# Two transformer layers on one core: identity products ahead of a projection, shared blocks released by bank, a weight split and transposes placed later, an input copy between convolution copies

## The diff under test

1. In the loop of the projections, for sequence 1 only, PE waits for all four sigmoids and all four denominators and then issues `keep_busy(20)` into bank 7, ahead of its wait for the projection's operand.
2. Behind the expert loop, the first four blocks of `shared_in(1, ...)` (banks 2 to 5) go ahead of the wait for VectorE's last result copy, the last two behind it, and all of them ahead of the wait on ScalarE's copy.
3. `conv_out(0)` gets a callback: ScalarE makes the two rounded inputs of `modulated(5, ...)` between the rounded and the whole copy of the third convolution block; its two whole copies stay behind `conv_out(0)`.
4. `decay_rates` waits for a semaphore of its own on ScalarE's logarithm rather than for ScalarE's step count of 6.
5. VectorE's `weight_low` of `f2` leaves its place between norm 6 and `modulated1(6, ...)` and runs inside `ffn_hidden(0, ...)`, in `other_sequence(1)`.
6. `transposes(7, ...)` goes behind three token tiles of `ffn_out(0)` rather than two.
7. PE's wait for `hT_whole` of sequence 1 moves from before `ffn_in(1, ...)` to before its third block, the first to write banks 4 and 5.

```diff
@@ -323,7 +323,7 @@
             "wm1_in", "w1_in", "conv_in", "gate_in", "w2_in", "f13_in", "f2_in", "out_out")]
 
         act_step, dve_step, pool_step = sem("act_step"), sem("dve_step"), sem("pool_step")
-        silc_ready = sem("silc_ready")
+        silc_ready, lam_ready = sem("silc_ready"), sem("lam_ready")
         modps_done = sem("modps_done")
         modrow_ready = sem("modrow_ready")
         modT_done = sem("modT_done")
@@ -623,6 +623,10 @@
                     pe.wait_ge(wg_ready, B)
                 preload_x(b, RES_BANKS[b])
                 pe.wait_ge(wg_ready, b + 1)
+                if b:
+                    pe.wait_ge(sig_ready, CT * B)
+                    pe.wait_ge(den_ready, CT * B)
+                    keep_busy(20, bank[7][:, 0:P])
                 pe.wait_ge(yT_ready, CT * (b + 1))
                 project(b, RES_BANKS[b])
             pe.wait_ge(route_in, 32)
@@ -780,9 +784,10 @@
                     pe.nop()
 
 
+            shared_in(1, range(4))
             pe.wait_ge(y_ready, 4 * last_q + 4)
+            shared_in(1, range(4, 2 * SHT))
             pe.wait_ge(xgT_ready, 4 * last_q + 5)
-            shared_in(1, range(2 * SHT))
 
             def choice_sums(t):
 
@@ -904,6 +909,8 @@
                     n = HT * b + pair[-1]
                     if n >= 3:
                         pe.wait_ge(fhid_ready, n - 2)
+                    if n == HT + 2:
+                        pe.wait_ge(hT_whole, CT * 4)
                     waits = {0: [(0, f13_high, CT)] + [(k, hT_ready, CT * (6 + b) + k + 1) for k in range(CT)],
                              1: [(0, f13_low, CT)], 2: [(k, hT_low, CT * (2 + b) + k + 1) for k in range(CT)]}
                     products(*[(bank[2 + 2 * ((HT * b + h) % 3) + up][:, :],
@@ -935,10 +942,9 @@
             pe.wait_ge(gates_ready, 2 * RT * B)
             ffn_in(0, range(HT))
             recur_out(1, (fhid_ready, 6), [OUT_BANKS[t // 2] for t in range(TB)])
-            ffn_out(0, (hT_whole, CT * 3), range(2))
+            ffn_out(0, (hT_whole, CT * 3), range(TB - 1))
             transposes(7, 1, (fhid_ready, HT), (4, 5))
-            ffn_out(0, None, range(2, TB))
-            pe.wait_ge(hT_whole, CT * 4)
+            ffn_out(0, None, range(TB - 1, TB))
             pe.wait_ge(x_done, 4)
             ffn_in(1, range(HT))
             ffn_out(1, (x_done, 5), range(TB), last_done)
@@ -954,7 +960,7 @@
             settle()
             step(act.activation(wneg[:, :], wneg[:, :], ACT.Copy, scale=-1.0))
 
-            def modulated(n, b, layer, sh, sc, banks=(0, 1)):
+            def modulated(n, b, layer, sh, sc, banks=(0, 1), only=None):
 
                 if n in (0, 2, 4):
                     act.wait_ge(modcol_ready, n // 2 + 1)
@@ -962,6 +968,8 @@
 
                     for dst, done in (([xh[:, c, :] for c in range(CT)], hT_ready),
                                       ([xw[:, c, :] for c in range(CT)], hT_whole)):
+                        if only is not None and only is not done:
+                            continue
                         for c in range(CT):
                             if done is hT_ready:
                                 act.wait_ge(normT_done, CT * n + c + 1)
@@ -1180,7 +1188,7 @@
             settle()
             step(act.activation(sp[:, 2, :], sp[:, 0, :], ACT.Exp, scale=-1.0))
             settle()
-            step(act.activation(sp[:, 3, :], sp[:, 2, :], ACT.Ln, bias=1.0))
+            act.activation(sp[:, 3, :], sp[:, 2, :], ACT.Ln, bias=1.0).then_inc(lam_ready, 1)
 
             for i in range(4):
                 act.wait_ge(y_out[i], 16 * last_q + 16)
@@ -1209,7 +1217,7 @@
                             ins = act.activation(v, bank[2 + m][0:n, :], ACT.Silu, bias=par[0:n, P_B1 + m:P_B1 + m + 1])
                         ins.then_inc(done, 1)
 
-            def conv_out(b):
+            def conv_out(b, between=None):
                 if b:
                     act.wait_ge(ix_ready, b)
                     act.wait_ge(gates_done, 5 * b)
@@ -1219,6 +1227,8 @@
                     for v, done in ((hch[0:n, m, :], hc_high), (hc[0:n, m, :], hc_whole)):
                         act.activation(v, bank[(7, 5, 6)[m]][0:n, :], ACT.Identity,
                                        bias=par[0:n, P_CB + m:P_CB + m + 1]).then_inc(done, 1)
+                        if between and m == RT - 1 and done is hc_high:
+                            between()
 
             def gate_sigmoids(b):
                 if b:
@@ -1282,8 +1292,8 @@
             weight_high(gateh, gatew, (gate_in, 16 * RT), gate_high)
             hadamard_copies(range(2, 4))
             weight_high(w2h, w2w, (w2_in, 16), w2_high)
-            conv_out(0)
-            modulated(5, 1, 1, SA, CA)
+            conv_out(0, lambda: modulated(5, 1, 1, SA, CA, only=hT_ready))
+            modulated(5, 1, 1, SA, CA, only=hT_whole)
             recur_hidden(1)
             for k in range(CT):
                 weight_high(f13h[:, k, :], f13w[:, k, :], (f13_in, 16 * 2 * CT), f13_high)
@@ -1765,7 +1775,7 @@
 
 
             def decay_rates():
-                dve.wait_ge(act_step, 6)
+                dve.wait_ge(lam_ready, 1)
                 step(tt(sp[:, 3, :], sp[:, 3, :], sp[:, 1, :], ALU.add))
                 settle()
                 ts_(sp[:, 4, :], sp[:, 3, :], -8.0, None, ALU.mult)
@@ -1965,12 +1975,13 @@
             hadamard_adds(4)
             residual(X2, 0, ga1[:, 0, :], 3, 3, tmp1)
             layer_norm(6, x2)
-            weight_low(f2l, f2w, f2h, (f2_high, 1), f2_low)
             modulated1(6, 0, SB, CB)
             input_low(6)
             gated_input(1)
 
             def other_sequence(h):
+                if h == 1:
+                    weight_low(f2l, f2w, f2h, (f2_high, 1), f2_low)
                 if h == 2:
                     recurrence_inputs(1)
                 if h == 3:
```

## What the kernel has to compute

```python
h = _layernorm(x) * (1 + ca) + sa
x = x + ga * _L0_attn_ref(h, ...)        # RWKV recurrence, then a projection
h = _layernorm(x) * (1 + cb) + sb
x = x + gb * _L0_ffn_ref(h, ...)         # 32 experts, 6 per token, plus a shared expert
h = _layernorm(x) * (1 + ca) + sa        # layer 1 has its own sa .. gb
x = x + ga * _L1_attn_ref(h, ...)        # hidden, dilated convolution, gated linear recurrence, projection
h = _layernorm(x) * (1 + cb) + sb
x = x + gb * _L1_ffn_ref(h, ...)         # silu(h W1) * (h W3), Hadamard transform, W2
```

## Where the time went without the edit

| | |
|---|---|
| median of 3 runs | 456.1 us |
| lowest, highest | 455.63, 461.22 us |
| the profiled execution, its own time | 457.98 us |
| span of the profiled execution (first to last instruction) | 456.2 us |
| mean granted clock of PE over the span | 0.955 |

### Its profile

How to read it: one execution, slowest core, us unless ns; L and a number is a source line. 1 busy time by engine, 2 the same in 40 slices (tenths; PEclk the granted TensorE clock), 3 DMA queues, 4 the chain that set the end, 5 groups by cost and what they waited for, 6 DMA issues and landing times. The chain is left out here.

```text
span 456.2 us, 6195 instructions
## 1 busy us (share of the span) xinstructions
PE 415.4 (91%) x1943; PEld 307.0 (67%) x1944; DVE 296.5 (65%) x711; ACT 204.3 (45%) x363; POOL 128.2 (28%) x137
## 2 busy tenths in 40 slices
PE   6898758987799999999998889999899989989996
PEld 6452337745577777777776637677677767788886
DVE  4899996789544444444444465878585987975542
ACT  2578944423222222222222247373597478712430
POOL 1000001001677777777777500710000000000000
PEclk9989787699799999999999979999999999999999
DMA  8987663592233333333337249911400000000001
GB/s 278 416 346 160 150 159 101 188 425 97 84 101 103 104 103 103 98 105 96 103 103 273 79 134 386 334 46 31 178 0 0 2 0 1 0 1 14 34 0 46
DMA packets 22073, 56.85 MB, mean 125 GB/s; under 512 B 3232, under 2 KB 13218, under 8 KB 21060
## 3 DMA queue, kind: packets, MB, share of 16 engines
q1 hardware_dynamic: 16628, 41.77, 27.0%
q0 software_dynamic: 5424, 14.82, 10.3%
HBM read 46.08 MB, written 10.50 MB: 124 GB/s over the span
## 5 line engine op out<-in xcount | busy, mean ns | idle before, releaser
L712 PE MATMUL bank<-arena,tile_mem 128*128 x224 | 76.7, 466 | 0.0
L1325 POOL DMA_INDIRECT tile_mem<-h_dram,gidx x57 | 56.0, 982 | 53.7 <-DVE gidx L1687 36.6
L1313 POOL TENSOR_TENSOR rstd<-ve,mhalf 128x4 f32<-128x4 f32 x8 | 8.1, 1013 | 202.5 <-DVE ve L1448 202.5
L1332 POOL DMA_INDIRECT y_dram<-norm,didx x56 | 55.3, 988 | 23.6 <-issue 13.4
L1703 DVE TENSOR_TENSOR tile_mem<-tile_mem,bank 128x176 f32<-128x176 f32 x56 | 18.9, 338 | 63.6 <-ACT tile_mem L1137 63.6
L728 PE MATMUL bank<-arena,tile_mem 88*128 x224 | 57.7, 379 | 0.8 <-DVE tile_mem L1698 0.8
L728 PEld LDWEIGHTS bank<-arena,tile_mem 88*128 88x128 f32 x224 | 42.3, 189 | 15.8 <-issue 1.3
L821 PE MATMUL bank<-x_r,f_r 128*128 128x512 f32 x192 | 45.1, 394 | 2.2 <-DVE x_r L1882 2.1
L712 PEld LDWEIGHTS bank<-arena,tile_mem 128*128 128x128 f32 x224 | 38.7, 193 | 12.1 <-issue 0.5
L1132 ACT ACTIVATE tile_mem<-bank 128x256 f32<-128x256 f32 x57 | 21.9, 384 | 50.6 <-PE bank L705 50.6
L1137 ACT ACTIVATE tile_mem<-bank 128x176 f32<-128x176 f32 x56 | 17.8, 317 | 58.8 <-PE bank L712 58.8
(11 more groups left out here) (276 smaller groups left out, 717.7 us busy)
## 6 DMA issues: line engine op xcount, KB each, us to landing
arena<-w_gu SPq DMA_DIRECT2D x3, 2112.0 KB, 13.0
arena<-w_dn SPq DMA_DIRECT2D x4, 1408.0 KB
arena<-w_gu SPq DMA_DIRECT2D x2, 2464.0 KB, 21.1
arena<-y_dram SPq DMA_DIRECT2D x6, 768.0 KB, 8.3
arena<-w_f SPq DMA_DIRECT2D x6, 512.0 KB, 7.7
arena<-w_conv SPq DMA_DIRECT2D x5, 320.0 KB
arena<-wmod SPq DMA_DIRECT2D x3, 512.0 KB, 9.1
arena<-wmod SPq DMA_DIRECT2D x2, 768.0 KB, 10.9
```

The lines of the kernel that those rows point to most:

```text
L712: mm = pe.matmul(bank[2 + r % 2][:, 0:2 * M], xgT[r % 2][:, k * P:(k + 1) * P], gu[:, bass.ds(e[k], 2 * M)], start=(k == 0), stop=(k == CT ...
L1325: pool.indirect_dma_start(out=xg[j % 4], out_offset=None, in_=h2_dram, in_offset=bass.IndirectOffsetOnAxis(ap=gidx[:, j:j + 1].bitcast(U32 ...
L1332: pool.indirect_dma_start(out=y_dram, out_offset=bass.IndirectOffsetOnAxis(ap=didx[:, j:j + 1].bitcast(U32), axis=0), in_=yt[j % 4], in_of ...
```

## On the chip

The kernel now needs 1.3% less time.

| | before | changed |
|---|---|---|
| median of 10 runs each | 457.72 us | 452.23 us |
| lowest, highest | 455.63, 461.77 | 449.63, 455.32 |
| ratio, 95% interval | | 0.9873, [0.9835, 0.9911] |
| profiled execution, its own time | 457.98 | 449.7 |
| its span | 456.2 | 447.9 |

A forecast was written before the change was run, and what follows sets the result against it. PE, busy 91% of the span, was taken as the bound, nearly every stall of it being time. Terms 1.7 + 0.35 + 0.55 + 0 + 1.2 + 1.65 = 5.45 us, from the 456.1 median, gave 450.7; range 448.5 to 454.0.

The forecast's parts named there:

- identity products: Ahead of sequence 1's projection: 20 products in PE's idle time hold the clock; 1.7 us, bounds 0 and 2.5.
- shared blocks: Behind the expert loop: four blocks no longer wait on VectorE's last copy; 0.35 us, bounds below 0 and above 1.23.
- input copy: Layer 1 convolution: ScalarE's modulated inputs start at 322.53 rather than 323.10; 0.55 us, bounds 0 and 0.6.
- logarithm's semaphore: Rates of decay: VectorE waits for ScalarE's logarithm, which is over by then; zero.
- weight split: VectorE's f2 split moves from before the modulation into idle time of the hidden loop; 1.2 us, bounds 0.4 and 1.3.
- last transposes: One more output projection tile goes ahead and covers PE's idle time before them; 1.65 us, bounds 1.2 and 1.7.
- first rival: Clock not held at sequence 1's projection, or the second slow stretch eats the gain; sum 3.75, time 452.4, chance 0.2.
- the one on the slow stretch behind it: Low clock up to 88.5 us: same end keeps 0.8 us of 1.7; earlier end keeps all and up to 0.8 more.
- sign I had named: Shared products start under 0.6 us after the loop's last product; otherwise the loop exit is the bound.
- second rival: VectorE or ScalarE becomes the bound in layer 1; 0.55 + 1.2 shrink to 0.4, time 452.0, chance 0.15.
- third rival: Slow stretches ending at 88 and over the products at 263.85 shorten; 2 us more gain, 448.7, chance 0.1.
- fourth, gathers: Expert loop: gathers collide with weight transfers on all four buffers, 6.2 us more, 456.9; from three stalls on; chance 0.03.

The follow-up runs named there:

- e11: Changed kernel plus identity products behind the one-hot products before the gathers (3 after each of the last four tokens' groups, then 10); median 449.88 us, ratio to before 0.9807.
- e12: e11 plus more identity products: around the transposes of both sequences and around the last tile's down products; median 448.51 us, ratio to before 0.9775.
- e10: Changed kernel with 40 identity products in place of 20; median 455.19 us, ratio to before 0.9924.
- e2: Kernel before plus only the 20 identity products and their two waits; median 457.36 us against 459.08, ratio 0.9943.
- e7: Changed kernel with the input copy back behind both convolution copies; executed once, transposes of norm 5 to norm 6 take 51.47 us.
- e8: Changed kernel with all shared blocks back behind the wait for VectorE's last copy; executed once, PE idles 1.24 us there in place of 1.02.
- e9: Changed kernel with 10 identity products in place of 20; median 450.40 us, ratio to before 0.9815.
- e4: Changed kernel with 40 transposes of the identity in place of the 20 identity products; median 451.93 us, ratio to before 0.9836.
- e5: Changed kernel with the f2 weight split back between norm 6 and the modulation; executed once, norm 6 to projection takes 25.96 us.
- e6: Changed kernel with the last transposes back behind two token tiles; executed once, projection of sequence 1 to the last layer's inputs takes 18.53 us.
- e3: Changed kernel without identity products and with shared blocks in their old place, so only the edits of layer 1; median 454.30 us, ratio to before 0.9883.
- e1: Changed kernel without the 20 identity products and their two waits; median 454.48 us, ratio to before 0.9889.

## Looking back

### Why the prediction was right, and where it was not

The predicted time was 450.7 us with 448.5 to 454.0; measured 452.2, and the change of 5.45 us stands against 5.8 (4.1 to 7.6). The time is 1.5 us off, and so is the base it was taken from: the median of before is 457.7 in ten executions, 456.1 in the three that the forecast had. The terms:

| part | predicted | found |
|---|---|---|
| identity products | 1.7 (0 to 2.5) | in single profiles 4.6 up to the first gather (4.2 to 4.8 over the ten kernels) and 4.6 up to norm 4 (2.1 to 4.7 without e11 and e12); 2.6 (1.3 to 3.9) timed alone |
| shared blocks | 0.35 | 0.0 to 0.2 |
| input copy | 0.55 | 0.57 |
| logarithm's semaphore | 0 | no wait before L1779; not tried alone |
| weight split | 1.2 | 1.37 |
| last transposes | 1.65 | 1.87 |

**The identity products.** Price and place were right: 4.70 us for a reckoned 4.6, in idle time, and the projection at 3.72 us. So was the rejection of the first rival. The step that failed is the one on the slow stretch behind it. I let it end at the same time, or earlier with up to 0.8 us more of gain; in the ten kernels with 20 or 10 products, or transposes in their place, it is 3.4 us long in place of 10.2 and lies ahead of the shared products, which saves 1.6 us more there (6.97 to 5.39), and the rest in the transposes and router products of sequence 1. So the term, 1.7 with a bound of 2.5, was too small for this stage by 2.9. P to G is 43.1 to 43.7 us in all of these and in e10, 47.9 to 48.1 in the three without.

What I did not see at all is that the slow stretches behind move as well. Before, the clock was low from 112.8 to 119.6, 4.2 us into the expert loop; with the products it falls during the one-hot stage (106.3 in the changed kernel), where PE is hardly idle but makes small products, and stays low until 5.7 to 6.4 us after the first tile. That is the stretch that e11 took away, and G to S fell from between 149.4 and 151.4 to 147.1. A second part, 1.3 to 2.0 us, comes with a fall of the clock at the loop's end, at 244 to 254 us, in the changed kernel, e2, e7, e8 and e10, whose G to S is 151.0 to 151.4; the others with the products have 149.4 to 149.7. It comes at the end of PE's wait for a gather there, and the traces tell the kernels apart: in these five one wait is 1.84 to 2.57 us long, in all others the longest is 1.06 to 1.70. (The length alone does not decide it: ahead of the projection 2.82 us of idle time passed in e9 without a fall.) The changed kernel, then e9:

```profile
246.22 0.67 PE L709 MATMUL bank<-con,tile_mem 128*128 128x128 f32 x2 [2.46 <-DMA tile_mem<-h_dram,gidx]
...
247.59 0.44 PE L709 MATMUL bank<-con,tile_mem 128*128 128x128 f32 x2 [1.40 <-DMA tile_mem<-h_dram,gidx]
```

Why the gathers make one long wait here and two shorter ones there is open; no edit explains it. This part is moved rather than lost: e4, e5, e6 and e9 have a stretch of 3.4 us over the shared products in its place (12.1 to 12.2 us for 10.56), the changed kernel, e2, e7 and e10 have none there; only e8 has both. In the changed kernel's profile what G to S lost, 2.5 us, S to 4 gave back.

So in the profiles the identity products are worth 4.6 us, and by the medians about 2: 5.8 less the 3.8 of layer 1 and up to 0.2 of the shared blocks, or the 2.6 of e2. The gap is mostly that the profiled execution is 2.5 us under its kernel's median; which stages were longer in the others is not recorded. The forecast of 1.7 is near the medians' value, but not by its working: the gain up to the gathers was more than twice as large, and slow stretches that its sum did not hold took part of it. That the sum came out to 0.4 us is in part luck.

**The shared blocks.** The sign I had named, a start under 0.6 us after the loop's last product, did not come (1.02 us): as I had said for that case, something other than the copy, taken to be the loop exit, is nearly all of the wait. e8 gives 0.22 us, e3 as little idle time without the edit. So 0.35 was too much, by 0.13 at least.

**The copies** came out to 0.02 us, and the missing slack was there: VectorE's low part waited 0.60 us and its next reader was not late.

**The split.** PE waits for ScalarE's sigmoids now (0.65 us, L1245), as reckoned, and the hidden loop swallowed the split: in the rows above it runs at 378.85 between products that do not wait for it, and the stage equals e5's less 1.37. The size is nearer the 1.3 of the first product than the 1.2 I took for fear of VectorE's chain. The second rival is out: PE shows no new idle time of over 1 us in the feed-forward of sequence 0.

**The last transposes** gave 1.87, of which the idle time is 1.65. The remaining 0.22 also stands in e6; I had not counted what an idle time adds around itself: in the stream a group of 8 rows starts 0.95 us after the one before (404.69 to 405.64), at an idle time it runs its whole 1.11 us first, which is 0.16 of the 0.22; the transposes behind it take 0.06 more (1.09 for 1.03).

**Confidence.** The third rival, shorter slow stretches, was given 0.1 and is half of what happened: one stretch shortened, another grew. The fourth, gathers, did not come as told: one gather at the loop's end held PE 2.46 us in place of 1.55, not three or more of them.

### What to carry to other kernels

Filling PE's idle time with products that nobody reads pays when PE is the bound behind it, costs nothing while they end before the operand, and costs the whole excess beyond (40 products: 3.5 us up to the gather). Follow the clock past the stage that you mend: work that arrives earlier meets the next slow stretch elsewhere, so a gain that is clear in one stage must be looked for in the next two, and a loss too. Compare a single profile with its kernel's median before you read a gain off it: here one was 2.5 us under. The three edits that only changed the order of PE's, ScalarE's and VectorE's work on known waits were costed from one timeline to 0.02, 0.17 and 0.22 us; the wait at the loop's end was not, as little of it was the wait that the profile named.

### What the runs showed of the hardware

- The clock fell while PE was hardly idle. In e12 it fell at 77.5, after 9 us in which PE had no idle time over 0.2 us, the last of its work being identity products, router products of 32 columns and transposes; in the changed kernel it fell at 106.3, in the one-hot stage, with idle times of 0.61 and 0.46 us in the 10 us before. It did not fall after 2.82 us of idle time behind 10 identity products (e9).
- 40 transposes of the identity held the clock where 20 products of it do (e4), and 10 products do as well (e9).
- In some kernels the time of an execution goes with the mean granted clock: e1 has 457.4 to 458.1 us at 0.951 and 451.5 to 454.1 at 0.966 to 0.970. In others it does not: e4 has 450.4 us at 0.970 and 453.9 at 0.974. The kernels with products before the gathers have the higher clocks and a small spread, e11 2.1 us at 0.973 to 0.981 and e12 2.4 at 0.985 to 0.992, over six executions each; the changed kernel has 5.7 over ten.
- Transfers landing later move the stage behind the loop by as much as a slow stretch: at clock 1.00 throughout, S to 4 took 23.5 us in the changed kernel and 25.2 in e7, where ScalarE waited 4.17 us for them in place of 2.38.
- Between the last product in the hardware loops and the first behind them PE passes about 1.0 us (0.94 to 1.04 in nine kernels) for which the profile names no other engine, and products queued ahead of that point run during it (e12: 0.18 us of idle time left, 1.07 us from the last real product to the next).
